# Waiting for each pair of indirect transfers before GpSimd issues the next, in a mixture-of-experts layer

### What does this kernel compute?

```python
x = x + tanh(g_xattn[0]) * xattn(layernorm(x), ctx, ctx, mask, Wq, bq, Wk, bk, Wv, bv)
x = x + tanh(g_ffn[0]) * ffn(layernorm(x), Wfc_s, bfc_s, Wproj_s, bproj_s, Wr, Wfc, bfc, Wproj, bproj)

def ffn(x, ...):                        # C = 256, hidden 1024, N_EXPERTS = 8, TOP_K = 2
    shared = new_gelu(xf @ Wfc_s + bfc_s) @ Wproj_s + bproj_s
    probs = softmax(xf @ Wr)
    topk_p, topk_i = top_k(probs, TOP_K)
    topk_p = topk_p / sum(topk_p)
    gate = zeros((N, N_EXPERTS)).at[arange(N)[:, None], topk_i].add(topk_p)
    for e in range(N_EXPERTS):
        h = new_gelu(xf @ Wfc[e] + bfc[e]) @ Wproj[e] + bproj[e]
        routed = routed + h * gate[:, e:e + 1]
    return shared + routed
```

### What was edited?

In both stages GpSimd waits, before the pair of indirect transfers of a token tile, until the pairs of all earlier tiles have landed. In the gather, where each part has a semaphore of its own, the wait ahead of a part's first tile is for the whole part before it. Which transfers are issued, their order and their sizes stay as they were.

```diff
@@ scatter
             for t in range(TILES):
+                if t > 0:
+                    pool.wait_ge(scattered, 16 * TOPK * t)
                 for k in range(TOPK):
                     nc.gpsimd.indirect_dma_start(out=x_sorted, out_offset=bass.IndirectOffsetOnAxis(ap=pos[:, k, t:t + 1], axis=0),
                                                  in_=y2_all[:, t, :], in_offset=None, bounds_check=ROWS - 1, oob_is_err=False)\
@@ gather
             for j, (t0, t1) in enumerate(OUT_PARTS):
-                for t, k in [(t, k) for t in range(t0, t1) for k in range(TOPK)]:
-                    nc.gpsimd.indirect_dma_start(out=zg[k][:, t, :], out_offset=None, in_=z_rows,
-                                                 in_offset=bass.IndirectOffsetOnAxis(ap=pos[:, k, t:t + 1], axis=0),
-                                                 bounds_check=ROWS - 1, oob_is_err=False).then_inc(gathered[j], 16)
+                if j > 0:
+                    u0, u1 = OUT_PARTS[j - 1]
+                    pool.wait_ge(gathered[j - 1], 16 * TOPK * (u1 - u0))
+                for t in range(t0, t1):
+                    if t > t0:
+                        pool.wait_ge(gathered[j], 16 * TOPK * (t - t0))
+                    for k in range(TOPK):
+                        nc.gpsimd.indirect_dma_start(out=zg[k][:, t, :], out_offset=None, in_=z_rows,
+                                                     in_offset=bass.IndirectOffsetOnAxis(ap=pos[:, k, t:t + 1], axis=0),
+                                                     bounds_check=ROWS - 1, oob_is_err=False).then_inc(gathered[j], 16)
```

### What did one profiled run look like?

The page is one execution under the profiler, slowest core; times in us unless marked ns, Lnnn a source line. Parts: engine busy times, 40 slices in busy tenths (PEclk is TensorE's granted clock), DMA queues, the critical chain, the costliest instruction groups (busy, mean ns, idle before and its releaser), DMA issues. The chain is left out here.

```text
span 686.2 us, 14487 instructions
## 1 busy us (share of the span) xinstructions
PE 601.2 (88%) x4589; PEld 572.0 (83%) x4589; DVE 514.8 (75%) x1147; ACT 395.6 (58%) x1177; POOL 125.6 (18%) x157
## 2 busy tenths in 40 slices
PE   5779999999999887339999999999999999995364
PEld 4568899899899887229999999999999999994164
DVE  3678888888897885015998989898989898971058
ACT  2577788778788721022767667676767676730011
POOL 1111000000000026740001010101010110157700
PEclk9979999999999999559999999999999999997568
DMA  7787900162001142227367576767676677323312
GB/s 221 216 228 218 323 1 17 50 189 68 16 1 32 32 155 93 99 84 261 121 198 254 196 250 206 241 216 233 226 229 221 225 228 227 109 77 100 99 54 84
DMA packets 96072, 104.63 MB, mean 152 GB/s; under 512 B 15149, under 2 KB 87465, under 8 KB 95913
## 3 DMA queue, kind: packets, MB, share of 16 engines
q1 hardware_dynamic: 92969, 95.85, 44.3%
q0 software_dynamic: 3072, 8.39, 3.8%
HBM read 77.91 MB, written 26.32 MB: 152 GB/s over the span
## 5 line engine op out<-in xcount | busy, mean ns | idle before, releaser
L1043 ACT ACTIVATE h_f<-scores,b_now 128x256 f32<-128x256 f32 x186 | 78.0, 472 | 125.4 <-remote 70.0
L943 ACT ACTIVATE prob<-scores,negmax 128x154 f32<-128x154 f32 x256 | 97.3, 394 | 42.8 <-DVE negmax L1140 37.9
L1327 DVE CAST ht_hi<-h_f 128x512 fp32r<-128x512 f32 x124 | 57.1, 461 | 66.0 <-ACT h_f L1043 35.4
L844 PE MATMUL scores<-rows_turned_hi,fc_hi 128*128 128x256 f32 x372 | 103.6, 279 | 2.7 <-issue 2.7
L844 PE MATMUL scores<-rows_turned_hi,fc_lo 128*128 128x256 f32 x372 | 103.6, 279 | 2.6 <-issue 2.6
L844 PE MATMUL scores<-rows_turned_lo,fc_hi 128*128 128x256 f32 x372 | 103.3, 278 | 2.3 <-issue 2.2
L971 ACT ACTIVATE pj_hi<-raw_pj 128x512 fp32r<-128x512 f32 x100 | 60.2, 628 | 69.8 <-PE turned L858 69.8
L1333 DVE TENSOR_TENSOR ht_lo<-h_f,ht_hi 128x512 fp32r<-128x512 f32 x124 | 85.8, 692 | 3.4
L858 PE MATMUL products_pv<-pj_hi,ht_hi 128*128 128x256 f32 x248 | 76.2, 307 | 8.8 <-DVE ht_lo L1333 6.9
L858 PE MATMUL products_pv<-pj_hi,ht_lo 128*128 128x256 f32 x248 | 71.9, 290 | 5.6 <-issue 5.6
L858 PE MATMUL products_pv<-pj_lo,ht_hi 128*128 128x256 f32 x248 | 72.0, 290 | 3.5 <-issue 3.2
(11 more groups left out here) (186 smaller groups left out, 1684.7 us busy)
## 6 DMA issues: line engine op xcount, KB each, us to landing
raw_pj<-in_L_ffn_Wproj_dram SPq DMA_DIRECT2D x46, 512.0 KB, 4.7
raw_fc<-in_L_ffn_Wfc_dram SPq DMA_DIRECT2D x23, 1024.0 KB, 5.1
rows<-x_sorted SPq DMA_DIRECT2D x23, 256.0 KB
z_rows<-y_sb SPq DMA_DIRECT2D x23, 256.0 KB, 2.3
x_sorted<-zeros SPq DMA_DIRECT2D x5, 1024.0 KB, 10.8
v_blocks_hi<-zeros SPq DMA_DIRECT2D x4, 640.0 KB, 7.3
v_blocks_lo<-zeros SPq DMA_DIRECT2D x4, 640.0 KB, 7.8
vs_hi<-v_blocks_hi SPq DMA_DIRECT2D x4, 640.0 KB, 4.6
```

The costliest lines, as they stand in the source:

```text
L844: last = mm(h_bank[p][:, c * BN:(c + 1) * BN], w[:, k, hid], xx[:, k, :], start=k == 0 and i == 0, stop=k == KC - 1 and i == 2)
L943: last = A(prob[:, n, h * KV:(h + 1) * KV], s_bank[u % S_BANKS][:, (h - h0) * KV:(h - h0 + 1) * KV], ACT.Exp, bias=negmax[:, par, j, hf, h ...
L1043: last = A(h_f[:, p, c, :], h_bank[p][:, c * BN:(c + 1) * BN], ACT.Gelu_apprx_tanh, bias=b1_now[:, par, 2 * p + c:2 * p + c + 1])
L1327: V.tensor_copy(ht_hi[:, pair, :], h_f[:, p]).then_inc(dv, 1)
```

### What were the times without the change?

| | us |
|---|---|
| median of 3 runs, without the profiler | 637.55 (636.7 to 637.77) |
| span of the profiled execution | 686.2 |
| busy in the profiled execution: TensorE matmuls | 601.2 (88%) |
| VectorE | 514.8 (75%) |
| ScalarE | 395.6 (58%) |
| GpSimd | 125.6 (18%) |

### Did it help?

Slower: a run takes 11.1% more time than it did.

| | us |
|---|---|
| before, median of 4 runs | 637.66 (636.7 to 638.57) |
| with the change, median of 4 runs | 708.03 (707.75 to 708.54) |
| ratio | 1.1109, 95% interval 1.1093 to 1.1125 |
| span of the profiled execution with the change | 706.2 |

The change makes the kernel 70.4 us slower. This time the span fits the time: the profiled execution has a span of 706.2 us and took 708.3. The profiled execution of before, with a span of 686.2 us, was an odd one: seven timed executions of before, run beside the experiments, had spans of 635.1 to 640.9 us, each about 2 us under its own time.

The account below looks back on a forecast made before the run. The prediction took GpSimd's issue chain to bound both stages: 30 us of waits in the scatter and 30 in the gather, less 4 of slack, give 56 us more than the measured 637.55, so 694 us, between 655 and 722.

Parts of the forecast that it names:

- The stall in the profile is not in the timed run: Scatter and gather stretches: some 30 us in each look like stall, most of it taken to be the profiling's.
- Without the stall GpSimd's issue bounds both stages: Scatter and gather: TensorE would want sorted rows at about 290 us, before the scatter's end at about 302; GpSimd's chain bounds.
- 2.0 us a wait, 30 us a stage: Waits between pairs: an estimated 2.0 us for each pair, 15 times, so 30 us in the scatter and 30 in the gather.
- A few us are slack: Both stages together: 4 us of the 60 us of added waits are slack, which gives 56 us.
- The other side: Both stages: pauses end a real stall, giving back up to 30 us each; about 622 us with 1.5 us landings; faster 0.10.

### Why was the prediction right, and where its terms were short?

**The main cause.** GpSimd's chain of issues bounds the kernel in both stages, and each wait puts the part of a landing that used to overlap with the next issue onto that chain. There are 15 such waits in each stage. The gap between two pairs went from 0.30 us to 2.2 us in most of the scatter, with two of 4.54 and 5.91 us, and to about 2.57 us in most of the gather. With the waits in the scatter alone the kernel took 675.1 us against 639.5 (35.6 more), with those in the gather alone 673.3 (33.8 more), and the whole change cost 70.4. From the first to the last issue the changed scatter takes 76.6 us against 41.0 where it was left alone, and the changed gather 75.2 against 41.2. Together that is 69.6 us more, which leaves under 1 us for anything else.

**"The stall in the profile is not in the timed run": right in substance, its reason not shown.** The prediction saw TensorE nearly idle in both stretches (9 matmuls in 10 us) and, as the profiled span was 49 us above the measured time, took most of that for an effect of the profiler. Seven timed executions of the unchanged kernel had spans of 635.1 to 640.9 us, not 686.2, and a mean granted clock of 0.971 to 0.976, not 0.935. In the profiled execution of the kernel with the gather alone changed, the same scatter code ran beside 88 matmuls in 10 us, and with the scatter alone changed so did the same gather code; the spans were 669.0 and 674.2 us, for executions of 671.0 and 676.3. So the stall is not part of the kernel. But those two executions were profiled as well, and have no stall there, so profiling as such, or the recording of back-to-back transfers, does not produce it. What did in that one execution stays open.

**"Without the stall GpSimd's issue bounds both stages": right.** The prediction had TensorE want the first sorted rows some 12 us before the scatter's end. With an unchanged scatter TensorE waited 8.3 us for them, with the change 44.0 us; with an unchanged gather VectorE waited 9.0 us for its parts, with the change 44.3 us. It is worth seeing where the scatter's wait ends up: the load is issued 2.5 us after the last scatter in both kernels (299.2 and 301.7 us, 335.9 and 338.4 us), so all of the added time passes through to TensorE.

**"2.0 us a wait, 30 us a stage": the term that was short.** The estimate came from the landings of SyncE's plain stores of 128 and 256 KB (1.7 and 2.3 us). That an indirect transfer of GpSimd would cost the same had no row behind it, so the close match in the scatter is partly luck. In the trace of the change the 15 waits of the scatter take 39.5 us, and less 15 x 0.30 us of ordinary gap that is 35.0 us. Thirteen of them are about 1.9 us each beyond the gap, as estimated; two are 4.24 and 5.61 us, and these two fall where the expert weights are loaded and the DMA engines are full. The gather adds 34 us by its issues (75.2 us from the first to the last into `z_second`, against 41.2 us where it was left alone), about 2.3 us a wait. So two stages of 34 to 36 us stand in place of two of 30.

**"A few us are slack", 4 us taken off: wrong.** The stage left alone already kept TensorE or VectorE waiting (8.3 and 9.0 us), and the two halves alone add up to 69.4 us of the 70.4. Without this term and with 35 us a stage the sum is the measured one; with both the prediction said 56 us more, and the kernel took 70.

**The other side, "the pauses end a real stall and give back up to 30 us a stage": did not occur.** There was no stall to end. At the place where the trace of before had 9 matmuls in 10 us, the unchanged scatter code of the kernel with only the gather changed has 88.

**How long a landing takes.** The trace of the change has 2.4 us from issue to landing for a scatter of 128 KB and 2.8 for a gather. The Trainium skill, page "DMA: Bandwidth & Descriptors", section "Anatomy of one DMA — SWDGE (gpsimd) path", gives a fit of 2.0 us plus bytes over 436e3 for a DMA issued by GpSimd. For 128 KB an estimate by it is 2.3 us. The trace agrees for the scatter; the gather is above it, and there the measurement decides. Beside full DMA engines two waits of the scatter took 4.54 and 5.91 us, against 2.22 us in quiet traffic. The same page of the Trainium skill, section "Latency and other measured facts", says that the fixed part is mostly the round trip to memory and gets smaller with a lighter load. The trace agrees in the direction. Whether the round trip grew, or the transfer stood behind the weights' bytes, no run here separates.

### What carries over to other kernels?

A wait for a transfer before the next is issued costs the part of the landing that the next issue used to cover, once for each wait, and all of it shows if the issuing engine's chain bounds the stage; so find out first whether anyone waits for that chain. Keeping one pair in flight (waiting for the pair before the last) made 28 waits cost 7.6 us, where 30 waits for the last pair cost 70, and what was left of it came where landings were slow. When a profiled span is far above the measured time, do not argue from its idle stretches: look at the same code in another kernel's trace.

### What did the runs show that was not expected?

Landings of the same 128 KB scatter took 2.4 us in quiet traffic, but the wait for one grew from 2.22 to 5.91 us while 4 MB of expert weights were in transit (DMA share 1.02 to 1.07 in four kernels). It hit whichever pair the kernel had in flight at that time, and one pair of depth did not hide it.

In the odd execution of before, TensorE did not stop in the stalled stretch: it started a matmul or two at a time, with gaps that are near multiples of 0.7 us, and waited for nothing that the profile shows. The timeline of TensorE there:

```profile
284.69 0.57 PE L844 MATMUL turned<-rows_turned_hi,fc_lo 128*128 128x256 f32 x1 [0.34 <-issue]
286.08 0.37 PE L844 MATMUL turned<-rows_turned_lo,fc_hi 128*128 128x256 f32 x1 [0.82 <-issue]
287.49 0.57 PE L844 MATMUL turned<-rows_turned_hi,fc_hi 128*128 128x256 f32 x1 [1.04 <-issue]
289.58 0.37 PE L844 MATMUL turned<-rows_turned_hi,fc_lo 128*128 128x256 f32 x1 [1.52 <-issue]
```

The starts are 1.39, 1.41 and 2.09 us apart. In the scatter as in the gather the stretch begins some 11 us after the first indirect transfer is issued and ends a few us after the last. The later traces with the same back-to-back issue do not have it, and no run here tells why.
